# Transposed words go back to their own tile's place in the probabilities, with a buffer of planes for each tile

### Which function is being tuned?

```python
hn = group_norm(x)                                # 32 groups, then 8
q, k, v = conv1x1(hn, wq), conv1x1(hn, wk), conv1x1(hn, wv)
attn = softmax(einsum('bci,bcj->bij', q, k) * C ** -0.5, axis=-1)   # 1024 x 1024 for each image
o = einsum('bcj,bij->bci', v, attn)
x = x + conv1x1(o, wo)
```

### Which lines change?

The fetch no longer writes to a tensor of its own: the transposed words of tile t go to the place in probs where tile t stood, and ScalarE and VectorE read them from there with a stride, 128 words from each of four tiles. The tensor moved goes, and with it the wait of fetch 0 for the last quarter of the step before. There are four halves buffers in place of two. Tile 3 is copied, written and fetched whole, with no semaphore of its own for its second part.

```diff
-        halves = [sb(f"halves{i}", [P, 2, N], U16) for i in (0, 1)]
-        moved = sb("moved", [P, TILES, HALF])
+        halves = [sb(f"halves{i}", [P, 2, N], U16) for i in range(MOVED)]
...
+        def moved_quarter(b, first_key_tile, key_tiles):
+            keys = slice(first_key_tile * P, (first_key_tile + key_tiles) * P)
+            return probs[b % 2][:, 0:MOVED, keys].rearrange("p t (k q) -> p k t q", q=P)
+
+        def by_tiles(buffer):
+            return buffer.rearrange("p (k t q) -> p k t q", t=MOVED, q=P)
...
             def write_halves(b, tile):
                 n = moved_tile(b, tile)
-                for i, keys in enumerate(parts_of(tile)):
-                    sp.wait_ge(halves_ready, halved(b, tile, i))
-                    sp.dma_start(planes[n][:, :, keys], halves[n % 2][:, :, keys]) \
-                        .then_inc(last_part_written if i else halves_written[n % 2], 16)
+                sp.wait_ge(halves_ready, n + 1)
+                sp.dma_start(planes[n], halves[tile][:, :, :]).then_inc(halves_written[tile], 16)
...
-            def fetch_transposed(b, tile, i=0):
-                n, keys = moved_tile(b, tile), parts_of(tile)[i]
-                if i:
-                    sp.wait_ge(last_part_written, 16 * (b - MOVED_FROM + 1))
-                else:
-                    sp.wait_ge(halves_written[n % 2], 16 * (n // 2 + 1))
-                if tile == 0 and b > MOVED_FROM:
-                    sp.wait_ge(trans_emptied, 2 * turn(b - 1, 3) + 2)
-                sp.dma_start_transpose(moved[:, keys.start // P:keys.stop // P, tile * P:(tile + 1) * P].bitcast(U16),
-                                       planes[n].rearrange("p h k -> (p h) k")[:, keys]) \
-                    .then_inc(last_part_ready if i else moved_ready, 16)
+            def fetch_transposed(b, tile):
+                n = moved_tile(b, tile)
+                sp.wait_ge(halves_written[tile], 16 * (b - MOVED_FROM + 1))
+                sp.dma_start_transpose(probs[b % 2][:, tile, :].rearrange("p (k q) -> p k q", q=P).bitcast(U16),
+                                       planes[n].rearrange("p h k -> (p h) k")) \
+                    .then_inc(moved_ready, 16)
...
             def halve(b, tile):
-                n = moved_tile(b, tile)
                 pool.wait_ge(pool_divided, divided(tile + 1, b)[1])
-                wait(pool, halves_written[n % 2], 16 * (n // 2))
-                if tile == 1:
-                    wait(pool, last_part_written, 16 * (b - MOVED_FROM))
-                for keys in parts_of(tile):
-                    pool.tensor_copy(halves[n % 2][:, :, keys], probs[b % 2][:, tile, keys].bitcast(U16)
-                                     .rearrange("p (k h) -> p h k", h=2)).then_inc(halves_ready, 1)
+                wait(pool, halves_written[tile], 16 * (b - MOVED_FROM))
+                pool.tensor_copy(halves[tile][:, :, :], probs[b % 2][:, tile, :].bitcast(U16)
+                                 .rearrange("p (k h) -> p h k", h=2)).then_inc(halves_ready, 1)
...
                 act.wait_ge(moved_ready, 16 * moved_tile(b, MOVED))
-                if quarter == 2:
-                    act.wait_ge(last_part_ready, 16 * (b - MOVED_FROM + 1))
-                source = moved[:, 2 * quarter:2 * quarter + 2, :].rearrange("p t q -> p (t q)")
-                act.activation(probs_t[quarter % 2][HIGH][:, :], source, ACT.Copy).then_inc(trans_high, 2)
+                source = moved_quarter(b, 2 * quarter, 2)
+                act.activation(by_tiles(probs_t[quarter % 2][HIGH][:, :]), source, ACT.Copy).then_inc(trans_high, 2)
...
-                    act.activation(ps_trans[:, :], source, ACT.Copy).then_inc(moved_copied, 1)
+                    act.activation(by_tiles(ps_trans[:, :]), source, ACT.Copy).then_inc(moved_copied, 1)
...
-                dve.tensor_tensor(low_part[:, :], source, high_part[:, :].bitcast(F32), ALU.subtract) \
+                dve.tensor_tensor(by_tiles(low_part[:, :]), source, by_tiles(high_part[:, :].bitcast(F32)), ALU.subtract) \
                     .then_inc(trans_emptied, 2)
```

More of the change, by code:

```diff
@@ L253, in two_blocks @@
         halves_ready = sem("halves_ready")
-        halves_written = [sem(f"halves_written{i}") for i in (0, 1)]
-        last_part_written = sem("last_part_written")
+        halves_written = [sem(f"halves_written{i}") for i in range(MOVED)]
         moved_ready = sem("moved_ready")
-        last_part_ready = sem("last_part_ready")
         moved_copied = sem("moved_copied")
@@ L520, in _ @@
                 fetch_transposed(b, MOVED - 1)
-                fetch_transposed(b, MOVED - 1, 1)
             store(IMAGES - 2)
@@ L1269, in low_moved @@
                 high_part, low_part = probs_t[quarter % 2]
-                source = ps_trans[:, :]
+                source = by_tiles(ps_trans[:, :])
                 if b < STEPS - 1:
```

### What does the profiler show before the change?

One profiled execution on the slowest core, in us unless ns is written; L12 is line 12 of the kernel. 1 busy time (PEld: TensorE's weight loads), 2 busy tenths in 40 slices (PEclk: granted clock), 3 DMA queues, 4 the chain that ended last, 5 costly groups with the idle time before them and its releaser, 6 DMA issues.

```text
span 271.3 us, 4100 instructions; the slowest of 8 cores (268.2 to 271.3 us)
## 1 busy us (share of the span) xinstructions
PE 256.3 (94%) x1337; PEld 210.5 (78%) x1337; DVE 219.4 (81%) x463; ACT 195.5 (72%) x318; POOL 158.4 (58%) x173
## 2 busy tenths in 40 slices
PE   7999999999999999998999999999999999993995
PEld 7988888888888776886878876887878876882873
DVE  2799978688987889987988899988988699875264
ACT  1459886699766699767996699857996699653341
POOL 4539612532979378953989378963989348631000
PEclk9999999999999999999999999999999999997799
DMA  5700000000189703796149903797249913898011
GB/s 156 232 1 2 0 2 1 0 1 2 79 163 249 132 0 155 164 205 98 79 99 255 189 3 156 188 220 120 94 123 263 158 78 155 173 206 166 0 41 39
DMA packets 58149, 30.16 MB, mean 111 GB/s; under 512 B 50960, under 2 KB 54544, under 8 KB 58128
## 3 DMA queue, kind: packets, MB, share of 16 engines
q1 hardware_dynamic: 58128, 29.90, 47.3%
HBM read 2.63 MB, written 14.68 MB: 64 GB/s over the span
## 4 chain that ended last, share of the span: by engine, by line
PE 39%; SPq 13%; DMA 12%; DVE 11%; POOL 10%; issue 8%; ACT 7%; ACTq 0%; POOLq 0%; DVEq 0%
SPq L509 10%; DMA moved<-planes 10%; POOL halves L605 6%; PE ps_trans L987 6%; DVE ps_scores L1248 5%; PE ps_out L877 4%; PE ps_out L879 4%; PE ps_out L878 4%; POOL probs L592 4%; PE ps_scores L961 4%; PE ps_scores L962 4%; PE ps_scores L964 4%; DVE probs_t_low L1276 3%; PE ps_scores L850 2%; SPq L495 2%
## 5 line engine op out<-in xcount | busy, mean ns | idle before, releaser
L592 POOL TENSOR_SCALAR probs<-probs,inv_sum 128x1024 f32<-128x1024 f32 x58 | 65.2, 1127 | 35.6 <-DVE inv_sum L1256 34.5
L1248 DVE CUSTOM_DVE_ANT_0 ps_scores<-ps_scores,row_term 128x1024 f32<-128x1024 f32 x62 | 76.1, 1227 | 9.5 <-PE ps_scores L964 8.2
L773 ACT ACTIVATE probs<-ps_scores,neg_max 128x1024 f32<-128x1024 f32 x62 | 69.3, 1118 | 7.8 <-DVE neg_max L1248 6.4
L744 ACT ACTIVATE probs_t_high<-ps_trans 128x512 fp32r<-128x512 f32 x74 | 40.3, 596 | 33.5 <-PE ps_trans L987 32.1
L877 PE MATMUL ps_out<-probs_t_high,v_high 128*128 128x512 f32 x128 | 55.9, 437 | 6.8 <-DVE probs_t_low L1276 5.9
L879 PE MATMUL ps_out<-probs_t_high,v_low 128*128 128x512 f32 x128 | 50.9, 397 | 0.0
L1264 DVE TENSOR_TENSOR probs_t_low<-ps_trans,probs_t_high 128x512 fp32r<-128x512 f32 x74 | 47.4, 683 | 4.1 <-ACT probs_t_high L744 4.1
L878 PE MATMUL ps_out<-probs_t_low,v_high 128*128 128x512 f32 x128 | 50.8, 397 | 0.0
L961 PE MATMUL ps_scores<-hn_s_high,g_high 128*128 128x512 f32 x122 | 49.9, 409 | 0.0
L962 PE MATMUL ps_scores<-hn_s_low,g_high 128*128 128x512 f32 x122 | 48.0, 393 | 0.0
L605 POOL COPY halves<-probs 128x2048 uint16<-128x2048 uint16 (+1 forms) x30 | 46.2, 1551 | 1.5
(11 more groups left out here) (147 smaller groups left out, 333.2 us busy)
## 6 DMA issues: line engine op xcount, KB each, us to landing
planes<-halves SPq DMA_DIRECT2D x18, 512.0 KB, 2.8
planes<-halves SPq DMA_DIRECT2D x12, 256.0 KB, 4.3
image<-in_x SPq DMA_DIRECT2D x3, 512.0 KB, 7.3
out<-image SPq DMA_DIRECT2D x3, 512.0 KB, 2.6
image<-in_x SPq DMA_DIRECT2D x2, 256.0 KB, 3.2
w_raw<-in_weights SPq DMA_DIRECT2D x4, 128.0 KB, 5.3
out<-image SPq DMA_DIRECT2D x2, 256.0 KB, 2.0
moved<-planes SPq DMA_TRANSPOSE x30, 5.7
```

The costliest lines, as they stand in the source:

```text
L592: pool.tensor_scalar(probs[parity][:, tile, :], probs[parity][:, tile, :], inv_sum[parity][:, tile:tile + 1], 1.0, ALU.mult, ALU.mult) \
L773: act.activation(probs[parity][:, tile, :], scores_banks(a, tile)[:, :], ACT.Exp, scale=-1.0, bias=neg_max[parity][:, tile:tile + 1], accu ...
L1248: dve.tensor_tensor_reduce(out=banks[:, :], in0=banks[:, :], in1=row_term[parity][:, tile:tile + 1].broadcast_to([P, N]), scale=-1.0, scal ...
```

### What were the times without the change?

| what | us |
|---|---|
| time, median of 2 runs (lowest, highest) | 276.26 (275.13, 277.39) |
| profiled execution: its time; span of its slowest core | 273.24; 271.3 |
| TensorE, VectorE, ScalarE, GpSimd busy | 256.3, 219.4, 195.5, 158.4 |
| DMA queue 1, share of 16 engines | 47.3% |
| planes<-halves, 512 KB: median from issue to landing | 2.8 |
| moved<-planes, whole or half tile: lowest, median, longest to landing | 3.4, 5.7, 7.9 |
| TensorE waiting, 92 to 245 us: for probs_t_low L1276 | 2.4 and 1.5 |
| TensorE waiting, from 245 us: for probs_t_low L1276, once | 4.4 |

### What was expected?

The prediction took a cycle through the transfers, closed by the first fetch's release, to bound the moved steps. Four steps' 2.8 us and the end's 1.5 us make 4.3: 276.3 - 4.3 = 272.0 us, 8 times in 10 between 268.5 and 275.5.

### Did it help?

The kernel now needs 1.3% less time.

| | before | after |
|---|---|---|
| median, us (lowest, highest; runs) | 275.39 (273.67, 278.94; 10) | 272.58 (270.54, 274.78; 11) |
| ratio, 95% interval | | 0.9871 (0.9821 to 0.9922) |
| profiled execution: time, span of its slowest core, us | 273.24, 271.3 | 271.66, 269.9 |
| spans of the eight cores: lowest, median, highest, us | 268.2, 270.4, 271.3 | 265.3, 267.9, 269.9 |
| ScalarE waiting for transposed words, mean of the eight cores, us | 6.0 | 3.1 |

The change made the kernel 1.3% faster.

A forecast was written before the change was run, and what follows sets the result against it.

The forecast's parts named there:

- its 4.3 us: Whole run: gain from four steps at about 0.7 us, 2.8 us, and about 1.5 us at the end.
- the fetch would go out about 3.2 us sooner: Sync queue: fetch of tile 0 may go out at about 197.3, once the second write is issued, not at 200.49.
- the words would land some 1.5 us sooner: Moved steps: with tile 3 copied, written and fetched whole, landing near 215, some 1.5 us sooner.
- The prediction's 5.7 us for a whole fetch: Tile 3's transposed fetch: median of 5.7 us, used to place the words' landing.
- its 2.8 us for the write: Tile 3's write: median landing of 2.8 us, used to place the words' landing.
- the allowance for queueing: Tile 3's write and fetch: queueing allowed for, without a size of its own, in putting the landing near 215.
- four steps would give 0.7 us each, 2.8 us: Four moved steps, now losing about 1.2 us each at ScalarE: about 0.7 us gained in each, 2.8 us.
- the end would give 1.5 us: End of the run, where TensorE waits 4.4 us: about 1.5 us gained.
- what lies beyond ScalarE's wait is slack: Moved steps: landing sooner than covers ScalarE's 0.88 us gains nothing; other slots run at TensorE's, ScalarE's and VectorE's pace.
- the strided reads and the four halves buffers bring and cost nothing: ScalarE's and VectorE's strided reads cost nothing; four halves buffers bring nothing by themselves, as GpSimd's copies show no wait.
- The way to slower: Quarter 0 waits for all of tile 3: landing slips 1.5 us in five steps, to 283.8 us; slower by over 2%: 0.08.

### Why was the prediction right, and which terms were off?

The main cause is the release of the first fetch. In the kernel before, the sync queue held fetch 0 of each step until the last moved quarter of the step before had been used, 15.8 us of waiting in five steps, and every later write and fetch of the step stood behind it in the queue. Since the words' landing starts the very quarters that release the next fetch, this closed a cycle through the transfers. With that one wait put back into the changed kernel, and nothing else, the kernel took 279.7 and 280.3 us instead of 272.6 (lowest 270.5); with the wait removed, the words put in the probabilities and the rest of the change left out it took 270.3 (lowest 268.8, the kernel before beside it 272.3 and 273.5). Measured was 272.58 us, ratio 0.9871 (0.9821 to 0.9922), and forecast 272.0.

That the time came so close is in part luck: the forecast took its 4.3 us from 276.3 us, the median of two runs, where the median of ten is 275.4. The gain itself was smaller, 2.8 us between the medians of all runs, 3.6 us by the ratio.

- That the fetch would go out about 3.2 us sooner: right. It went out 7.2 us after the first write of its step before and 4.0 us after it in the changed kernel, means of five steps and eight cores.
- That the words would land some 1.5 us sooner, the whole tile 3 taken into account: right in kind, too much for most steps. From the first write of a step to the landing of the words that its first quarter needs it took 23.3 us before and 22.4 us after, 0.9 us less, means of five steps and eight cores; in the last step 2.1 us less, in the four before it 0.6. Of the 3.2 us, about 1.0 was lost at once: the write of tile 2, the next in the queue, went out only 2.1 us sooner (7.5 us after the first write, not 9.6), as GpSimd's copy for it ended at 7.3 us. With tile 3 in two parts and no wait the landing came 1.7 us sooner (21.6 us), so another 0.4 went between tile 2 and tile 3; there the transfers had become slower, a median of 6.6 us to land for a whole fetch of tiles 0 to 2 where it was 5.9. The whole tile 3 took the last 0.8; it took as much with the wait put back (24.1 us). The prediction's 5.7 us for a whole fetch was a median with half fetches in it, and its 2.8 us for the write was too low: tile 3 took 5.0 us to write and 5.3 to fetch, medians of eight cores, and the allowance for queueing made up for most of this (the landing was put at 21.8 us after the first write).
- That four steps would give 0.7 us each, 2.8 us: this is the term that was mis-sized, and it had no working of its own. Before the last step ScalarE lost 3.5 us on a mean core, and after the change still 2.5 us, so they gave 1.0 us (another profiled execution of the changed kernel, on another chip, lost 1.6). Single steps still have a wait, up to 3.3 us, and its chain goes through the whole write and the whole fetch of tile 3 (5.44 and 7.46 us to land). With tile 3 in two parts and without the wait of fetch 0 the losses were down to 0.95 and 1.25 us in all, with four and two buffers.
- That the end would give 1.5 us: it gave 1.9 us, from 2.5 us of waiting in the last step to 0.6, means of eight cores. Together this is 1.0 + 1.9 = 2.9 us, where the sum said 4.3; what the end gave beyond its term makes up for little of what the steps fell short.
- That what lies beyond ScalarE's wait is slack: right as far as the profiles show. A step without a wait takes 29.24 us from first quarter to first quarter, and it takes 29.2 us as well on the core of the kernel before that did not wait (124.83 to 154.06 on core 1). The spans go with the waits from kernel to kernel: with the release alone a mean core waits 4.75 us less than before and the median span is 4.7 us shorter; with the whole tile alone it waits 3.4 us more and the span is 4.0 us longer.
- That the strided reads and the four halves buffers bring and cost nothing: right. ScalarE's copy took 1057 ns against 1058, VectorE's subtractions of the last step, the only ones that read the probabilities themselves, 1222 against 1224. Two parts with four buffers (lowest 269.3) are not faster than with two (268.8, on another chip).
- The way to slower, quarter 0 held up by all of tile 3, is real: in the kernel before, with the whole tile alone, it came, 279.0 and 282.8 us where the kernel before beside it had 272.3 and 273.5. In the change the release pays for it. Whether two parts would still make the changed kernel faster stays open: three runs each took 269.3 to 271.7 us with two parts and 270.35 to 271.3 with the whole tile, though ScalarE waits less with two parts (0.95 against 2.2 us on a mean core).

### What carries over to other kernels?

When a buffer is reused across steps, look whether its release stands in an in-order queue ahead of transfers that have nothing to do with it: the price is not the wait of that one transfer but the place of all behind it, and where the landing starts the work that gives the release, it is paid in every step. A place that is already free (here the tile that was just copied out) takes such a wait away without memory. Moving one transfer up does not move the chain as far: here 3.2 us at the first fetch became 1.7 us at the landing, as the next write had to wait for its own copy and the transfers took longer. Cutting the last transfer into parts matters most while that cycle is closed: the same whole tile cost some 7 us with the release standing (lowest times of 279.0 and 279.7 us against 272.3), and nothing that the times can tell without it. It made the words land 0.6 to 0.8 us later in both cases, but ScalarE lost 2.6 to 3.4 us by it with the release and 1.2 to 1.9 us without, where part of the delay fell into slack.

### What did the hardware show that was not expected?

A wait of ScalarE can cost more than itself where TensorE stops for it. In the changed kernel TensorE stood still for 2.51 us ahead of 191.04 on the slowest core; the granted clock of the stretches after it (the window's busy times by engine, then PEclk, DMA share, GB/s) fell from 1.00, full speed, to 0.57, close to the lower of its two levels, 1.2 GHz of 2.4, and came back by 196 us:

```profile
187.00:190.00 3.00, 1.53 (x7) 0.94 (x5) 0.60 (x2) 2.40 (x3) 0.99 (x1) 1.00 0.44 175
190.00:193.00 3.00, 1.96 (x8) 1.60 (x9) 2.66 (x4) 3.00 (x5) 1.76 (x2) 0.86 0.01 3
193.00:196.00 3.00, 3.00 (x12) 2.62 (x12) 2.31 (x7) 2.85 (x6) 2.87 (x3) 0.57 0.30 126
196.00:199.00 3.00, 3.00 (x17) 2.52 (x16) 2.58 (x6) 2.03 (x4) 1.91 (x2) 1.00 0.18 75
```

The matmuls of the same shape started 0.23 us apart before and 0.43 us apart in that stretch (TensorE's timeline: start, us):

```profile
185.16 0.40 PE L861 MATMUL ps_out<-probs_t_low,v_high 128*128 128x512 f32 x1
185.40 0.39 PE L862 MATMUL ps_out<-probs_t_high,v_low 128*128 128x512 f32 x1
...
194.50 0.63 PE L945 MATMUL ps_scores<-hn_s_low,g_high 128*128 128x512 f32 x1
194.93 0.63 PE L944 MATMUL ps_scores<-hn_s_high,g_high 128*128 128x512 f32 x1
```

That step took 33.19 us (154.41 to 187.60) with its wait of 3.34 us, and the first quarter of the next came 30.12 us later (217.72), 0.9 us over a step without a wait. In the same step TensorE stood still for 1.07 to 2.02 us on five other cores; their granted clock stayed at 1.00, and on the four of them that did not wait again the next first quarter came 29.23 to 29.25 us later. So the 0.9 us goes with the lower clock, though no run changes the clock alone. With the release put back, TensorE stood still for 4.72 us on the slowest core, ahead of 132.80, and the granted clock fell to 0.60 in the 3 us from 132; with the whole tile alone it fell to between 0.53 and 0.57 over 3 us in one step ahead of the last on three of the eight cores, the slowest among them, after pauses of 1.84, 1.93 and 2.21 us; as a pause of 2.02 us left it at 1.00 above, the length of the pause alone does not decide. The lower clock is likely a part of what these two kernels lose; how large a part was not measured. The Trainium skill, "TensorE: Matmul & The Clock Gate", section "What's actually happening", says that the throttled clock is the default and that activity releases it; the fall after the pause and the return under load agree.
